# An fp32r feed-forward stage that ends on one tile's chain: the last tile in two parts of 352 columns, and the down product's wait for h's low part put at its third pass

**Trace summary.** The page is one execution under the profiler, slowest core; times in us unless marked ns, Lnnn a source line. Parts: engine busy times, 40 slices in busy tenths (PEclk is TensorE's granted clock), DMA queues, the critical chain, the costliest instruction groups (busy, mean ns, idle before and its releaser), DMA issues.

```text
span 573.9 us, 13914 instructions
## 1 busy us (share of the span) xinstructions
PE 519.9 (91%) x4105; PEld 384.4 (67%) x4132; DVE 452.0 (79%) x1169; ACT 364.3 (63%) x704; POOL 270.3 (47%) x389
## 2 busy tenths in 40 slices
PE   2288999999999999999986789999999999999995
PEld 1134555555555555555543789999999999999994
DVE  1288888898988889898755588888888888898762
ACT  2224877877878778787786365556665555555642
POOL 3133334434344444343222466666666666666541
PEclk9999999999999999999998799999999999999999
DMA  7925454454454444423000000000000000000000
GB/s 224 232 65 150 120 140 121 124 147 121 121 147 118 127 116 138 135 80 98 4 3 0 2 10 17 14 18 18 18 18 18 18 18 18 9 18 19 19 20 27
DMA packets 43799, 40.63 MB, mean 71 GB/s; under 512 B 4728, under 2 KB 43512, under 8 KB 43768
## 3 DMA queue, kind: packets, MB, share of 16 engines
q1 hardware_dynamic: 43768, 40.26, 25.3%
HBM read 10.55 MB, written 4.19 MB: 26 GB/s over the span
## 4 chain that ended last, share of the span: by engine, by line
PE 79%; issue 5%; ACT 5%; DVE 4%; DMA 2%; POOL 2%; SPq 2%; another core or an unknown queue 0%; POOLq 0%; ACTq 0%; DVEq 0%
PE SC L958 20%; PE PV L958 12%; PE PV L912 12%; PE SC L880 10%; PE MX L894 9%; PE T L978 4%; PE T L822 3%; PE T L866 3%; PE T L983 2%; ACT KP L468 2%; PE T L829 2%; DVE MF L588 2%; ACT P L477 1%; DMA QS<-QP 1%; SPq L278 1%
## 5 line engine op out<-in xcount | busy, mean ns | idle before, releaser
L588 DVE TENSOR_REDUCE MF<-MX 128x2 f32<-128x512 f32 x256 | 170.1, 687 | 34.4 <-PE MX L894 31.6
L477 ACT ACTIVATE P<-SC 128x512 f32<-128x512 f32 x256 | 147.7, 599 | 45.4 <-PE SC L880 43.5
L894 PE MATMUL MX<-KS,QS 96*128 96x256 bf16 x512 | 104.3, 288 | 9.1 <-DMA QS<-QP 5.0
L880 PE MATMUL SC<-QS,KS 98*128 98x256 bf16 x512 | 99.2, 276 | 0.9 <-ACT P L477 0.5
L912 PE MATMUL PV<-P,VA 128*32 128x256 f32 x1024 | 82.5, 395 | 3.5
L880 PEld LDWEIGHTS SC<-QS,KS 98*128 98x128 bf16 x512 | 39.0, 98 | 58.5 <-ACT P L477 31.9
L426 POOL TENSOR_TENSOR HQ<-HN,hscale 128x704 f32<-128x704 f32 x32 | 44.6, 1394 | 66.4 <-DVE HN L741 66.4
L524 ACT ACTIVATE HH<-T 128x768 fp32r<-128x768 f32 x32 | 26.1, 814 | 77.9 <-PE T L978 77.9
L958 PE MATMUL SC<-WH,XH 128*128 128x352 f32 x256 | 68.0, 347 | 0.5 <-ACT XL L552 0.5
L894 PEld LDWEIGHTS MX<-KS,QS 96*128 96x128 bf16 x512 | 47.3, 100 | 30.5 <-DVE MF L588 18.0
L958 PE MATMUL SC<-WH,XL 128*128 128x352 f32 x256 | 62.4, 325 | 0.0
(11 more groups left out here) (109 smaller groups left out, 1015.8 us busy)
## 6 DMA issues: line engine op xcount, KB each, us to landing
KS<-KP SPq DMA_DIRECT2D x96, 128.0 KB, 2.4
QS<-QP SPq DMA_DIRECT2D x96, 128.0 KB, 2.5
X<-in_x SPq DMA_DIRECT2D x16, 256.0 KB, 2.8
C<-in_ctx SPq DMA_DIRECT2D x16, 256.0 KB, 3.0
out<-OB SPq DMA_DIRECT2D x32, 128.0 KB, 1.7
W<-in_L_ffn_w_down SPq DMA_DIRECT2D x1, 704.0 KB, 8.2
W<-in_L_ffn_w_gate SPq DMA_DIRECT2D x1, 640.0 KB, 5.2
W<-in_L_ffn_w_up SPq DMA_DIRECT2D x1, 640.0 KB, 6.3
```

The lines of the kernel that those rows point to most:

```text
L477: nc.scalar.activation(P[g % 2][:, j, :, :], SC[h % 3][:, :, :], ACT.Exp, scale=0.25).then_inc(exp_done, 1)
L588: nc.vector.tensor_reduce(MF[st.slot(off, 2)][:, :, h:h + 1], MX[h % 2][:, :, :], AX.X, ALU.max, negate=True).then_inc(mx_done, 1)
L880: last = nc.tensor.matmul(SC[h % 3][:, k, :], KS[r][0:ROWS, h, k * 128:(k + 1) * 128], QS[r][0:ROWS, h, :], start=True, stop=True)
L894: last = nc.tensor.matmul(MX[h % 2][:, q, :], QS[r][0:PROD, h, q * 128:(q + 1) * 128], KS[r][0:PROD, h, :], start=True, stop=True)
```

**Old kernel.**

- time, median of 3: 579.61 us (577.09 to 580.11)
- the profiled execution's own time, its span: 575.73 us, 573.9 us
- granted TensorE clock, mean: 0.991
- busy: TensorE, VectorE, ScalarE, GpSimd: 519.9, 452.0, 364.3, 270.3 us
- share of TensorE in the chain that ended last: 79%
- down product and inner products (L958), chain share: 20% into SC, 12% into PV

**Task.**

```python
def fp4_quant_dequant(x):                       # blocks of 16 along the last axis
    xb = x.reshape(shape[:-1] + (shape[-1] // 16, 16))
    scale = jnp.maximum(jnp.max(jnp.abs(xb), axis=-1, keepdims=True) / 6.0, 1e-12)
    idx = jnp.searchsorted(_MID, jnp.abs(xb / scale))
    return (_GRID[idx] * jnp.sign(xb) * scale).reshape(shape)

def fp4_linear(x, w):
    return jnp.einsum('bsk,nk->bsn', fp4_quant_dequant(x), fp4_quant_dequant(w))

# x and ctx: (16, 256, 256); w_gate, w_up: (704, 256); w_down: (256, 704); all float32
x = x + cross_attention(layernorm(x), ctx, ctx)  # 16 heads of 16
z = layernorm(x)
h = silu(fp4_linear(z, w_gate)) * fp4_linear(z, w_up)
x = x + fp4_linear(h, w_down)
```

**Patch.** In every step the wait for x's low part now stands ahead of the third pass of the inner product, and the wait for h's low part ahead of the third pass of the down product. The last tile (31) is quantised, transposed and evicted in two parts: columns 0 to 351 (transposed chunks 0 and 1) and 352 to 703 (chunks 2 to 5). Each part has PSUM banks of its own, as has its down product. The first part's limits are computed in step 31, ahead of the rounding of tile 30; its transposes stand within tile 30's down product, before the third pass.

```diff
--- before.py
+++ after.py
@@ -20,6 +20,7 @@
 FH = FI // 2
 HG = 4
 NG = H // HG
+ENDS = ((0, FH), (FH, FI))
 EPS = 1e-5
 PROD = 6 * DK
 
@@ -156,6 +157,7 @@
 
 
         fstats, fmv0, xmax0 = sb("fstats", [128, 6]), sb("fmv0", [128, 2]), sb("xmax0", [128, D // BLK])
+        hmax_end = sb("hmax_end", [128, FI // BLK])
         fve, frstd = ([sb(f"{n}{r}", [128, 2]) for r in range(2)] for n in ("fve", "frstd"))
         fneg, fbias = ([sb(f"{n}{r}", [128, 1]) for r in range(2)] for n in ("fneg", "fbias"))
         xscale, xinv = ([sb(f"{n}{r}", [128, D // BLK]) for r in range(2)] for n in ("xscale", "xinv"))
@@ -185,6 +187,8 @@
         fmv, xmax = PV[:, 1, 0:2], PV[:, 1, 16:16 + D // BLK]
         SQ = MXB[:, :, :, :].rearrange("p r q s -> p (r q s)").bitcast(int32)
         HSQ, XSQ = SQ[:, 0:FI], SQ[:, FI:FI + D]
+        HSQ_END = [G.bitcast(int32), SQ[:, 0:FI - FH]]
+        DP_END, HP_END = bank(SC[1])[:, 0:D], [XP.rearrange("p (b c) -> p b c", c=128), TA.rearrange("p (b c) -> p b c", c=128)]
         HP = T[:, :, :].rearrange("p a (b c) -> p (a b) c", c=128)[:, 0:NT, :]
 
         loaded = [sem(f"loaded{r}") for r in range(RING)]
@@ -238,6 +242,14 @@
         def tile(t):
             return X1[:, bass.ds(t * D, D)]
 
+        def half(z, n):
+            lo, hi = ENDS[n]
+            return z[:, lo:hi]
+
+        def half_scales(z, n):
+            lo, hi = ENDS[n]
+            return z[:, lo // BLK:hi // BLK]
+
         def blocks(z):
             return z.rearrange("p (b k) -> p b k", k=BLK)
 
@@ -408,12 +420,32 @@
                     pool.wait_ge(w_seq, st.times(LEAD, 4, 4))
                     gate(pool)
                     nc.gpsimd.tensor_tensor(blocks(ws), blocks(ws), each(winv[:, :]), ALU.mult).then_inc(w_scaled, 1)
+            LR = (TILES - 1) % 2
+
+            def scale_end(n):
+                pool.wait_ge(h_inv, TILES + n)
+                z = blocks(half(HN[LR], n))
+                nc.gpsimd.tensor_tensor(z, z, each(half_scales(hinv[LR], n)), ALU.mult).then_inc(hm_ready, 1)
+
+            def quantise_end(n):
+                pool.wait_ge(h_grid, TILES + n)
+                pool.wait_ge(hp_ready, TILES - 2)
+                nc.gpsimd.tensor_tensor(blocks(half(HQ[LR], n)), blocks(half(HN[LR], n)), each(half_scales(hscale[LR], n)),
+                                        ALU.mult).then_inc(hq_ready, 1)
+
             def ffn_step(st):
+                if st.first == TILES:
+                    scale_end(1)
+                    quantise_end(0)
+                    quantise_end(1)
+                    return
                 if st.has(-1):
                     r = st.slot(-1, 2)
                     pool.wait_ge(h_inv, st.times(-1, 1, 1))
                     nc.gpsimd.tensor_tensor(blocks(HN[r][:, :]), blocks(HN[r][:, :]), each(hinv[r][:, :]),
                                             ALU.mult).then_inc(hm_ready, 1)
+                if st.first == TILES - 1:
+                    scale_end(0)
                 if st.has(4):
                     r = st.slot(4, 2)
                     pool.wait_ge(fve_ready, st.times(4, 1, 1))
@@ -516,7 +548,31 @@
                 act.wait_ge(h_done, st.times(-1, 2, a + 1))
                 nc.scalar.activation(SG[a][:, :], G, ACT.Silu).then_inc(silu_done, 1)
 
+            LR = (TILES - 1) % 2
+            high_end, low_end = ([z[LR][:, 0:2, :], z[LR][:, 2:NT, :]] for z in (HH, HL))
+
+            def square_end(n):
+                act.wait_ge(hm_ready, TILES + n)
+                act.wait_ge(h_grid, TILES - 1)
+                act.wait_ge(silu_done, 2 * TILES)
+                nc.scalar.activation(HSQ_END[n], half(HN[LR], n), ACT.Square, scale=CURVE).then_inc(hsq_ready, 1)
+
+            def high_out(n):
+                act.wait_ge(hp_ready, TILES + n)
+                act.wait_ge(down_ready, TILES - 2)
+                nc.scalar.activation(high_end[n], HP_END[n], ACT.Copy).then_inc(hh_ready, 1)
+
+            def low_out(n):
+                act.wait_ge(hsub_ready, TILES + n)
+                nc.scalar.activation(low_end[n], HP_END[n], ACT.Copy).then_inc(ht_ready, 1)
+
             def ffn_step(st):
+                if st.first == TILES + 1:
+                    high_out(0)
+                    high_out(1)
+                    low_out(0)
+                    low_out(1)
+                    return
                 if st.has(-2):
                     r = st.slot(-2, 2)
                     act.wait_ge(hp_ready, st.times(-2, 1, 1))
@@ -531,7 +587,9 @@
                                          scale=frstd[r][:, 0:1]).then_inc(xn_ready, 1)
                 if st.has(0):
                     silu(st, 0)
-                if st.has(-1):
+                if st.first == TILES:
+                    square_end(1)
+                elif st.has(-1):
                     r = st.slot(-1, 2)
                     act.wait_ge(hm_ready, st.times(-1, 1, 1))
                     if st.has(1):
@@ -547,6 +605,8 @@
                 if st.has(-2):
                     act.wait_ge(hsub_ready, st.times(-2, 1, 1))
                     nc.scalar.activation(HL[st.slot(-2, 2)][:, :, :], HP, ACT.Copy).then_inc(ht_ready, 1)
+                if st.first == TILES - 1:
+                    square_end(0)
                 if st.has(1):
                     act.wait_ge(xsub_ready, st.times(1, 1, 1))
                     nc.scalar.activation(XL[st.slot(1, 2)][:, :, :].rearrange("p k t -> p (k t)"), XP,
@@ -727,7 +787,8 @@
                 dve.wait_ge(down_ready, st.times(-3, 1, 1))
                 if st.first - 3 >= 2:
                     dve.wait_ge(stored[r], st.turn(-5, 2, 16))
-                nc.vector.tensor_tensor(OB[r][:, :], DP, tile(st.item(-3)), ALU.add).then_inc(out_ready, 1)
+                dp = DP_END if st.first == TILES + 2 else DP
+                nc.vector.tensor_tensor(OB[r][:, :], dp, tile(st.item(-3)), ALU.add).then_inc(out_ready, 1)
 
             def block_limits(amax, scale, inv, done):
 
@@ -740,7 +801,30 @@
             def round_back(z, square, done):
                 nc.vector.scalar_tensor_tensor(z, square, BASE, z, ALU.add, ALU.subtract).then_inc(done, 1)
 
+            LR = (TILES - 1) % 2
+
+            def limits_end(n):
+                dve.wait_ge(h_done, 2 * TILES - 1 + n)
+                scale, inv, amax = (half_scales(z, n) for z in (hscale[LR], hinv[LR], hmax_end))
+                nc.vector.tensor_reduce(amax, blocks(half(HN[LR], n)), AX.X, ALU.max,
+                                        apply_absolute_value=True).then_inc(h_max, 1)
+                dve.wait_ge(h_max, TILES + n)
+                block_limits(amax, scale, inv, h_lim)
+                dve.wait_ge(h_lim, 2 * (TILES + n))
+                nc.vector.reciprocal(inv, inv).then_inc(h_inv, 1)
+
+            def round_end(n):
+                dve.wait_ge(hsq_ready, TILES + n)
+                round_up(half(HN[LR], n), HSQ_END[n], h_up)
+                dve.wait_ge(h_up, TILES + n)
+                round_back(half(HN[LR], n), HSQ_END[n], h_grid)
+
             def ffn_step(st):
+                if st.first == TILES:
+                    result(st)
+                    round_end(0)
+                    round_end(1)
+                    return
 
                 mean_var, amax = (fmv0[:, :], xmax0[:, :]) if st.first < 0 else (fmv, xmax)
                 if st.first == 0:
@@ -773,6 +857,8 @@
                                             ALU.mult).then_inc(fneg_ready, 1)
                 if st.has(0):
                     inner(st, 0)
+                if st.first == TILES - 1:
+                    limits_end(0)
                 if st.has(-1):
                     dve.wait_ge(hsq_ready, st.times(-1, 1, 1))
                     round_up(HN[st.slot(-1, 2)][:, :], HSQ, h_up)
@@ -783,7 +869,10 @@
                 if st.has(-1):
                     dve.wait_ge(h_up, st.times(-1, 1, 1))
                     round_back(HN[st.slot(-1, 2)][:, :], HSQ, h_grid)
-                if st.has(0):
+                if st.first == TILES - 1:
+                    inner(st, 1)
+                    limits_end(1)
+                elif st.has(0):
                     inner(st, 1)
                     r = st.slot(0, 2)
                     dve.wait_ge(h_done, st.times(0, 2, 2))
@@ -795,7 +884,7 @@
                     round_up(XN[r][:, :], XSQ, x_up)
                     dve.wait_ge(x_up, st.times(2, 1, 1))
                     round_back(XN[r][:, :], XSQ, x_grid)
-                if st.has(0):
+                if st.has(0) and st.first != TILES - 1:
                     r = st.slot(0, 2)
                     dve.wait_ge(h_max, st.times(0, 1, 1))
                     block_limits(hmax, hscale[r][:, :], hinv[r][:, :], h_lim)
@@ -949,29 +1038,31 @@
                         if j == 3:
                             values(st, g, 1)
 
-            def three(dst, high, low, w_high, w_low, count):
-
-
-                terms = [(x, w) for x, w in ((high, w_high), (high, w_low), (low, w_high))]
-                for i, (x, w) in enumerate(terms):
```

(63 more changed lines are left out.)

**Forecast.** TensorE was taken to set the pace at 7.44 us a steady tile; 3.1 (h's wait) + 2.4 (last tile) + 0.2 (x's wait) = 5.7 us, taken as 5.4, gave 574.2 us, range 571.5 to 577.3.

**Outcome.** New time over old: 0.9827, so faster.

| | before | after |
|---|---|---|
| time, median (lowest to highest) | 578.41 us (576.39 to 580.2, 6 runs) | 568.53 us (565.9 to 569.69, 6 runs) |
| profiled execution: its time, its span | 575.73, 573.9 us | 569.69, 567.9 us |
| mean granted TensorE clock of the profiled execution | 0.991 | 0.985 |

The ratio is 0.9827 (95% interval 0.98 to 0.9854): 9.9 us faster, where 5.4 were forecast. The forecast of 574.2 us was counted from the 579.61 us of three executions; the six of the kernel before have a median 1.2 us lower. Executions of one kernel differ in how long the granted clock stands at half (1.2 of 2.4 GHz): the before profile is of one of its quickest, the after profile of one of its slowest, so the spans differ by only 6.0 us.

A forecast was written before the change was run, and what follows sets the result against it.

The forecast's parts named there:

- the two large terms: Steady stage, 3.1 us from moving the wait for h's low part; end of the kernel, 2.4 us from splitting the last tile.
- what the wait for h's low part costs over 28 tiles: Down product's first weight load in the steady stage: held back about 0.11 us a tile, 28 x 0.11 = 3.1 us.
- The 0.3 us taken off the sum: Down product: 5.4 us taken instead of 5.7, as the first load may still not be hidden under the subtraction.
- the sum: Whole kernel: 3.1 + 2.4 + 0.2 = 5.7 us faster, taken as 5.4.
- The strongest way to end slower: Mid-pass waits break hidden weight loads: 62 x 0.11 = 6.8 us lost against 2.4 gained, 584 us; slower by over 0.5%: 0.04.
- The last tile: End of the kernel: cut in two, the 5.74 us chain falls to some 3.3 us, 2.4 us less.
- Tile 30's transposes: Delayed 0.7 us by VectorE's first-part limits; tile 30's down product gets it back, two passes no longer awaiting the low part.
- The wait for x's low part: The other moved wait: binds only in the first one or two tiles, perhaps 0.2 us.

**Why the prediction was wrong.**

The forecast was 574.2 us (571.5 to 577.3), and the measured median is 568.53. The direction was right, and so was what each of the two large terms rests on. The step that failed is the size of the largest: what the wait for h's low part costs over 28 tiles was put at 3.1 us, and the traces show 5.9. Of the 5.7 us between forecast and median, 1.2 are the start: the forecast was counted from 579.61 us, and the kernel before has a median of 578.41.

- **Main cause, found but mis-sized: the down product's first weight load waited for h's low part.** The prediction took 0.11 us a tile for all 28. That was read from one of the last tiles, at 541 to 544 us. In 22 of them, those in the engines' loop, the first down pass came 0.24 us late, and in the others 0.09: over 28 tiles the traces show 5.9 us (211.67 against 205.78). With this wait moved alone the kernel took 570.26 us against 578.97: this wait is the main cause of the 9.9 us. That run's 8.7 us are more than the 5.9 us by which its 28 tiles got shorter, and where the rest comes from stays open. The 0.3 us taken off the sum, in case the load should still not be hidden under the subtraction, were not needed: in the changed kernel it starts with the subtraction (both at 547.16). The tiles' spacing would have told: in the kernel before, transposes of tiles in the loop lie 7.59 us apart (401.29, 408.88) and those of the last ones 7.44 (537.63, 545.07).
- **Why it was larger in the loop.** Written out with no loop, the kernel before took 575.6 us against 578.06, with 7.45 us a tile. In the loop ScalarE's eviction of the low part starts 0.08 us later behind the subtraction, and TensorE's load 0.07 us later behind the eviction. Both fall on the one chain that was tight. The changed kernel, with and without the loop, takes 7.35 us a tile. A first idea, that two further waits were passed only after the late one, fell: the kernel before with the late one put last of the three took 577.36 us against 578.97 and still 7.58 us a tile in the loop. With that order the load came 0.12 us behind the eviction outside the loop too, and those tiles took 7.51 us and not 7.45. So what makes a wait be passed later stays open.
- **The strongest way to end slower did not happen.** Waits in the middle of a stream of matmuls were feared to cost 0.11 us each. In the changed kernel the passes on either side of the moved wait start 0.72 us apart (547.28, 548.00 and 548.72), as passes with none between. Nor did a further wait matter that had long been met: the changed kernel with a third one back at the first pass took 569.21 us, at the same 7.35 us a tile. The Trainium skill, "TensorE: Matmul & The Clock Gate", section "Architectural detail: the array is 16× 32×32, not 1× 128×128", says that TensorE's queue can pull a weight load ahead of matmuls in flight. The traces agree: the load starts with the subtraction (both at 547.16) once nothing holds it.
- **The last tile, right but a little small.** The forecast was 2.4 us and the traces show 2.9. From the last transposes to the last addition it went from 5.74 to 3.50 us, where 3.3 were expected. Tile 30's transposes got later behind tile 29's by 0.47 us (7.68 against 7.21), where 0.7 were expected. Its down product got that back and more, since two passes run beside the eviction. The split leans on the moved wait: alone it gave 575.38 us against 578.97, and at a like mean clock only 1.3 to 2.2 us. In that run tile 30's down product started 1.51 us behind its subtraction, and in the changed kernel 0.45.
- **The wait for x's low part brought nothing that shows.** It was put at 0.2 us. At the one place where it bound, TensorE starts 0.65 us earlier behind the subtraction and then waits as much longer for GpSimd: 3.18 us from that subtraction to the next transposes, before 3.19.
- **The clock was not in the sum.** In the traces the two large terms give 8.8 us. At the same mean clock of 0.985 six executions of the kernel before average 577.93 us and three of the changed kernel 569.09, also 8.8 us; but at 0.988 three of each average 577.85 and 567.35, which is 10.5. So the 1.1 us left of the 9.9 are within what such averages scatter by. A part of them may go with the clock: 19 executions of the kernel before have a mean of 0.9835, eight of them 0.978 or 0.979, and six of the changed kernel 0.9865. Whether the change itself keeps the clock up, or the executions drawn differ, was not settled; the interval of the ratio (8.4 to 11.6 us) holds both.

**What to carry to other kernels.**

A price per tile read from one tile holds for its own kind of step. Before multiplying, compare the spacing of the same instruction in the loop's body, ahead of it and behind it. A wait belongs at the first instruction that reads what it protects: moved two passes down, the one for h's low part brought more than the split of the last tile with all its added code.

**What the runs showed of the hardware that was not expected.**

Waits in an engine's loop were passed later than the same waits written out: 0.12 us and not 0.05 from the eviction's end to the weight load, 0.64 and not 0.56 from the subtraction to the eviction. The profile books the loop's 0.23 us as "issue", not as a wait for ScalarE. The loop is not the only thing that does it: with the wait for h's low part put last of three, the load came 0.12 us behind the eviction outside the loop as well (542.98 to 543.10). The runs don't tell which part is the comparison with a register, which other work of the loop, and which the order of the waits.

Executions of one kernel differ by how long TensorE falls to half clock around its pauses. Stretches of the kernel before (clock 0.991), then of its written-out form (0.979):

```profile
304.00:324.00 20.00, 13.90 (x90) 9.56 (x83) 10.45 (x41) 9.61 (x21) 8.13 (x16) 0.74 0.00 0
324.00:344.00 20.00, 16.37 (x109) 15.16 (x108) 16.65 (x52) 11.00 (x24) 12.03 (x17) 1.00 0.02 7
552.00:574.00 22.00, 15.49 (x108) 13.69 (x106) 8.43 (x17) 7.04 (x10) 5.56 (x4) 1.00 0.08 25
```

```profile
304.00:324.00 20.00, 14.14 (x87) 9.43 (x86) 10.43 (x41) 9.82 (x21) 7.75 (x15) 0.67 0.00 0
324.00:344.00 20.00, 16.39 (x96) 15.16 (x96) 15.07 (x44) 8.89 (x19) 10.44 (x14) 0.91 0.00 1
552.00:574.00 22.00, 17.76 (x105) 16.07 (x103) 8.04 (x15) 7.03 (x10) 5.55 (x4) 0.84 0.06 19
```

The work is all but the same, and the clock (last column but two) is lower in each stretch, with the last tiles' pauses among them. For the kernel before, executions at 0.991 average 575.64 us, and those at 0.979 average 579.89: 4.3 us that no change of the code made. A gain of a few us should be read at a like clock.
